# Four stages of a four-layer decoder rebuilt: group norm with gate and projection, a projection loop, logits, and row lists

### Which function is being tuned?

```python
# first layer, self attention, after its scan (4 heads of 64 values)
mean = o.mean(-1, keepdims=True)
var = o.var(-1, keepdims=True)
o = (o - mean) / jnp.sqrt(var + EPS)
o = o.reshape(B, T, Hh * V) * gn_weight + gn_bias
o = o * jax.nn.silu(g)
return o @ W_o.T
...
# second layer, self attention, at its end
y = (yconv + xv * D_skip[None, :, None]) * x2
y = y.transpose(0, 2, 1)
y = y @ out_proj_w.T + u
...
# second layer, feed-forward (third: softmax first, gelu, no gate; first: one shared expert)
logits = xf @ Wr + br
topk_val, topk_idx = jax.lax.top_k(logits, K)          # K = 2 of 8 experts
scores = jax.nn.softmax(topk_val, axis=-1)
h = jnp.einsum('nd,edh->enh', xf, W1) + b1[:, None, :]
a, g = jnp.split(h, 2, axis=-1)
act = jax.nn.silu(a) * g
out_e = jnp.einsum('enh,ehd->end', act, W2) + b2[:, None, :]
...
out = jnp.sum(gathered * scores[:, :, None], axis=1)
```

### Which lines change?

The group norm, gate and projection of the first self attention become one block, `gate_out`, that works in four groups of four batches; the mean is removed from the value weights instead of the values, the gate is held transposed, and the group norm's weight and bias are applied after the transpose. `project_out` is left to the second layer alone, without its copy, unrolled, with three buffers and the product two batches behind the transpose. The logits of all routers are made batch by batch inside the layer norm, with tokens on partitions. In the routed feed-forwards the layer norm writes only the kept tile; the second biases are added to each expert tile's result instead of the stream; `list_rows` makes the row lists in a block of its own, in which the first weights and the first rows are fetched; the weights of the two picks are selected, and spread to `shares`, inside `expert_tiles`. The packs of the routed feed-forwards hold the second biases, and the router's bias, repeated on all partitions.

```diff
 def layer_norm(...)
+        direct = keep is not None and not two_pows
+        xn = None if direct else sb("ln_xn", [T, 4, D])
...
+                        if direct:
+                            v.tensor_scalar(keep[:, b * D:(b + 1) * D], xin, mv[:, 2 * b:2 * b + 1],
+                                            scale[:, b:b + 1], ALU.subtract, ALU.mult).then_inc(ndone.sem, 1)
+                            continue
...
+                    lag = 2
+                    for b in range(B + lag):
+                        if b < B:
+                            turn(b, b % 4)
+                        if per_batch is not None and b >= lag:
+                            if b == lag:
+                                pe.wait_ge(*k["pack_in"].at(32))
+                            pe.wait_ge(*nev.at(b - lag + 1))
+                            per_batch(pe, b - lag)
...
+def logits_of(k, E, w):
+    def logits(pe, b):
+        for c in range(2):
+            last = pe.matmul(k.ps[0:T, 6, b * E:(b + 1) * E], k.XT[:, c, b * T:(b + 1) * T], w[:, c, :], start=(c == 0),
+                             stop=(c == 1))
...
 def router(...)
-                        last = pe.matmul(k.ps[0:E, g % 2, 0:GT], w[:, c, :], k.XT[:, c, g * GT:(g + 1) * GT],
-                                         start=(c == 0), stop=(c == 1))
...
-                    for j in range(GB):
-                        last = pe.transpose(k.ps[0:T, 2 + u, j * E:(j + 1) * E], lt[:, u, j * T:(j + 1) * T],
-                                            k.ident[0:E, 0:E])
...
+                    v.tensor_tensor(lg[:, :, :], of, bias.unsqueeze(1).broadcast_to([T, B, E]), ALU.add)
...
+def list_rows(k, route, consts, ahead):
+            def _(sp):
+                ahead["weights"](sp)
+            def _(g):
+                g.wait_ge(*s["rg_rows"].at(1))
+                ahead["rows"](g)
+            def _(pe):
+                for c in range(4):
+                    pe.wait_ge(*s["rg_hot"].at(c + 1))
+                    for n in range(c * part, (c + 1) * part):
+                        last = pe.matmul(k.ps[0:KT, 6, 0:2 * (most - 1)], place[:, n, :],
+                                         owned[:, n, :, :].rearrange("p w q -> p (w q)"), start=(n == 0),
+                                         stop=(n == picks - 1))
...
 def place_tokens(...)
-                for n in range(PICKS):
-                    ch.link(v.tensor_tensor(hit[:, :, :], slot[:, :, :],
-                                            pick[:, n:n + 1, :].broadcast_to([T, E, B]), ALU.is_equal))
-                    ch.link(v.tensor_tensor(hit[:, :, :], hit[:, :, :], g3, ALU.mult))
-                    ch.link(v.tensor_reduce(route.weight[:, n, :], by_token(hit), AX.X, ALU.add))
...
 def expert_tiles(...)
-                for n in range(PICKS):
-                    for b in range(B):
-                        act.activation(shares[:, n, b, :], k.ident[0:T, 0:T], ACT.Copy,
-                                       scale=route.weight[:, n, b:b + 1])
+                    act.activation(shares[:, bass.ds(t, 1), :].rearrange("p n t -> p (n t)"), k.ident[0:T, 0:T],
+                                   ACT.Copy, scale=route.weight[:, bass.ds(t, 1)])
...
+                    e = expert(mybir.EngineType.DVE, t)
                     v.wait_ge(*s["rg_down"].at(t + 1))
-                    v.tensor_copy(y[:, u, :], k.ps[:, 6 + u, 0:D]).then_inc(s["rg_y"].sem, 1)
+                    v.tensor_tensor(y[:, u, :], k.ps[:, 6 + u, 0:D], b2[:, bass.ds(e * D, D)], ALU.add).then_inc(
+                        s["rg_y"].sem, 1)
...
 def project_out(...)
+                    for c in range(2):
+                        last = pe.transpose(k.ps[:, b % 3, c * T:(c + 1) * T], of[:, b, c * KP:(c + 1) * KP],
+                                            k.ident[0:T, 0:T])
...
+                skewed([(0, turn), (2, product)])
...
 def sub_l0_attn(...)
+                heads = p("wv").rearrange("p (h d) -> p h d", d=D // 4)
+                ch.link(v.tensor_reduce(means[:, :], heads, AX.X, ALU.add))
+                ch.link(v.tensor_scalar(means[:, :], means[:, :], 4.0 / D, None, ALU.mult))
+                v.tensor_tensor(heads, heads, means[:, :].unsqueeze(2).broadcast_to([KP, 8, D // 4]),
+                                ALU.subtract).then_inc(centred.sem, 1)
...
-                        last = tall(n, wg, g, G_, int(what[1]))
+                        last = half(n, wg, g, G_, int(what[1]))
...
+def gate_out(k, name, p, O, gate):
+                def rise(b):
+                    act.wait_ge(*turned.at(b + 1))
+                    act.wait_ge(*gated.at(b - 2))
+                    for c in range(2):
+                        last = act.activation(lift[:, b % 3, c, :], k.ps[:, b % 3, c * T:(c + 1) * T], ACT.Identity,
+                                              bias=p("gn_b")[:, c:c + 1], scale=p("gn_w")[:, c:c + 1])
+                    last.then_inc(lifted.sem, 1)
...
+                skewed([(0, turn), (2, product)])
...
+                def spread(g):
+                    v.wait_ge(*squared.at(g + 1))
+                    ch.link(v.tensor_reduce(var[:, g, :], heads(sq[:, g % 2, :]), AX.X, ALU.add))
...
+                def by_gate(b):
+                    v.wait_ge(*lifted.at(b + 1))
+                    v.wait_ge(*silued.at(b // GB + 1))
+                    v.wait_ge(*done.at(b - 2))
+                    v.tensor_tensor(oT[:, b % 3, :, :], lift[:, b % 3, :, :], gate[:, :, b * T:(b + 1) * T],
+                                    ALU.mult).then_inc(gated.sem, 1)
...
+                spread(0)
+                spread(1)
+                norm(0)
+                skewed([(0, next_group), (0, by_gate), (2, add), (3, look)])
...
-             gn_w=on_rows(w["gn_weight"]), gn_b=on_rows(w["gn_bias"]), wo=by_rows(w["W_o"].T),
+             gn_w=columns(w["gn_weight"]), gn_b=columns(w["gn_bias"]), wo=by_rows(w["W_o"].T),
...
-        small = dict(router=by_rows(w["Wr"]), router_b=w["br"][:, None], b2=w["b2"])
+        small = dict(router=by_rows(w["Wr"]), router_b=on_rows(w["br"]), b2=on_rows(w["b2"]))
...
-        small = dict(router=by_rows(w["w_gate"].T), b2=w["b2"])
+        small = dict(router=by_rows(w["w_gate"].T), b2=on_rows(w["b2"]))
```

More of the change, by code:

```diff
@@ L272, in _, with turn @@
             def _(pe):
[L273 to L280, removed]
+                def turn(b, u):
+                    pe.wait_ge(*ndone.at(b + 1))
+                    pe.wait_ge(*nev.at(b - 3))
+                    for c in range(2):
+                        rows = slice(c * KP, (c + 1) * KP)
+                        of = chunks(keep[:, :], B)[:, b, rows] if direct else xn[:, u, rows]
+                        last = pe.transpose(k.ps[0:KP, u, c * T:(c + 1) * T], of, k.ident[0:T, 0:T])
+                    last.then_inc(ntr.sem, 1)
+                if direct or per_batch is not None:
+                    lag = 2
[7 more added lines that the diff above has]
+                            per_batch(pe, b - lag)
+                else:
+                    with pe.Fori(0, B // 4) as i:
+                        for u in range(4):
+                            turn(4 * i + u, u)
             @block.scalar
@@ L503, in _ @@
                 ch = Chain(v, k["vec_step"])
[L504 to L509, removed]
+                of = chunks(k.ps[0:T, 6, 0:B * E], B)
+                if bias is None:
+                    v.tensor_copy(lg[:, :, :], of)
+                else:
+                    v.tensor_tensor(lg[:, :, :], of, bias.unsqueeze(1).broadcast_to([T, B, E]), ALU.add)
                 ch.link(v.memset(ahead[:, :, :], 0.0))
@@ L569, in _ @@
             def _(pe):
-                def biases(i):
+                pe.wait_ge(*s["gs_copied"].at(1))
+                for q in range(B // 4):
+                    for j in range(4):
+                        last = pe.transpose(k.ps[0:n_g, q, j * T:(j + 1) * T], gs[:, 4 * q + j, :],
+                                            k.ident[0:T, 0:T])
+                    last.then_inc(s["gt_tr"].sem, 1)
+                for i in range(B // 2):
                     b = 2 * i
@@ L577, in biases @@
                     last.then_inc(s["gb_mm"].sem, 1)
[L579 to L600, removed]
             @block.scalar
@@ L610, in _ @@
             def _(v):
-                ch = Chain(v, s["vec_step"])
-                def add(i):
+                v.tensor_copy(gs[:, :, :], g3).then_inc(s["gs_copied"].sem, 1)
+                for i in range(B // 2):
                     b = 2 * i
@@ L672, in sub_ffn @@
     gates = k.tile(ctx, name + "_gates", [T, spec["experts"] * B], F32)
-    layer_norm(k, pack=(tile, dram, lay["_total"]))
+    E = lay["router"][2] // 2 if "router" in lay else None
+    layer_norm(k, pack=(tile, dram, lay["_total"]), per_batch=E and logits_of(k, E, chunks(p("router"), 2)))
     if spec["mode"] == "fixed":
@@ L761, in __init__ @@
         self.rows = k.tile(ctx, "rows", [KT, 2, self.tiles + 1], mybir.dt.int32)
```

(96 more changed lines are left out.)

369 lines of the change are left out of this document (166 added, 203 removed).

### Where does the old version spend its time?

The page is one execution under the profiler, slowest core; times in us unless marked ns, Lnnn a source line. Parts: engine busy times, 40 slices in busy tenths (PEclk is TensorE's granted clock), DMA queues, the critical chain, the costliest instruction groups (busy, mean ns, idle before and its releaser), DMA issues. The chain is left out here.

```text
span 3343.8 us, 57353 instructions
## 1 busy us (share of the span) xinstructions
PE 2799.0 (84%) x18661; PEld 1999.5 (60%) x18662; DVE 1519.8 (45%) x3568; ACT 1294.2 (39%) x3845; POOL 888.0 (27%) x570
## 2 busy tenths in 40 slices
PE   5653899969785989999689977899968998889799
PEld 2352566646454555555379844566637997776466
DVE  5676788840534133333532266665652001653211
ACT  1321677731442113333222221677733332772211
POOL 2351555510001022222113324454521221430000
PEclk8876999979898999999769977999976999898899
DMA  2000100000241010000236620100033555003000
GB/s 100 1 1 1 35 14 14 7 16 12 52 111 31 4 37 15 10 14 7 79 121 236 222 66 7 45 19 18 14 129 104 177 184 165 8 13 107 27 25 22
DMA packets 107205, 189.63 MB, mean 57 GB/s; under 512 B 56020, under 2 KB 81316, under 8 KB 95316
## 3 DMA queue, kind: packets, MB, share of 16 engines
q1 hardware_dynamic: 92834, 162.10, 15.3%
q0 software_dynamic: 6816, 18.62, 1.9%
q10 hardware_dynamic: 7442, 7.47, 0.8%
HBM read 169.46 MB, written 18.71 MB: 56 GB/s over the span
## 5 line engine op out<-in xcount | busy, mean ns | idle before, releaser
L1319 POOL TENSOR_TENSOR L_xattn_p<-L_xattn_p,L_xattn_ri 112x1500 f32<-112x1500 f32 (+1 forms) x192 | 435.8, 2270 | 640.3 <-DVE L_xattn_ri L1577 640.3
L1475 ACT ACTIVATE L_xattn_pT<-ps 125x448 f32<-125x448 f32 (+1 forms) x576 | 254.4, 476 | 371.0 <-PE ps L1393 370.7
L1487 ACT ACTIVATE L_xattn_p<-L_xattn_sa,L_xattn_ng 112x375 f32<-112x375 f32 x512 | 305.0, 598 | 70.4 <-DVE L_xattn_ng L1606 51.7
L1393 PEld LDWEIGHTS ps<-ident,L_xattn_p 112*125 112x125 f32 x1920 | 253.1, 190 | 115.4 <-ACT L_xattn_pT L1475 35.4
L1393 PE MATMUL ps<-ident,L_xattn_p 112*125 112x112 f32 x1920 | 294.7, 284 | 21.2 <-ACT L_xattn_pT L1475 11.3
L979 PEld LDWEIGHTS ps<-L_ffn_xsT,L_ffn_w 128*128 128x128 f32 x2240 | 265.5, 195 | 7.5 <-ACT L_ffn_xsT L1009 2.3
L979 PE MATMUL ps<-L_ffn_xsT,L_ffn_w 128*128 128x128 f32 x2240 | 266.5, 278 | 2.8 <-ACT L_ffn_xsT L1009 2.8
L267 POOL TENSOR_TENSOR ln_rstd<-ln_tmp,half 112x8 f32<-112x8 f32 x26 | 44.3, 1720 | 785.4 <-DVE ln_tmp L220 596.3
L1041 DVE COPY L_ffn_y<-ps 128x256 f32<-128x256 f32 x70 | 29.7, 424 | 374.9 <-PE ps L988 374.9
L988 PE MATMUL ps<-L_ffn_weights,L_ffn_hT 128*128 x840 | 192.9, 380 | 2.1 <-DVE L_ffn_hT L1052 2.1
L278 PE MATMUL ps<-ident,ln_xn 112*128 112x112 f32 x416 | 97.9, 395 | 108.8 <-DVE ln_xn L247 94.3
(11 more groups left out here) (403 smaller groups left out, 5266.5 us busy)
## 6 DMA issues: line engine op xcount, KB each, us to landing
L_ffn_w<-in_L_ffn_experts SPq DMA_DIRECT2D x74, 1024.0 KB, 5.1
L_attn_toeplitz<-L_attn_h SPq DMA_DIRECT2D x4, 3136.0 KB, 22.7
L_xattn_src<-in_ctx SPq DMA_DIRECT2D x32, 281.2 KB, 2.9
L_ffn_weights<-in_L_ffn_experts SPq DMA_DIRECT2D x8, 1028.0 KB, 15.0
L_xattn_src<-in_ctx SPq DMA_DIRECT2D x16, 375.0 KB, 3.0
L_xattn_keys<-in_ctx SPq DMA_DIRECT2D x16, 281.2 KB, 6.7
L_xattn_rows<-in_ctx_rows SPq DMA_DIRECT2D x16, 281.2 KB
L_ffn_weights<-in_L_ffn_experts SPq DMA_DIRECT2D x8, 516.0 KB, 8.5
```

The source lines that it names most:

```text
L1319: g.tensor_tensor(P[:, m % 4, :, :], P[:, m % 4, :, :], ri[:, m % 4, :].unsqueeze(2).broadcast_to([T, W, S2]), ALU.mult).then_inc(s["prob_ ...
L1393: last = pe.transpose(turned(t)[:, j * T:(j + 1) * T], P[:, m % 4, j, kc * KW:(kc + 1) * KW], k.ident[0:T, 0:T])
L1475: act.activation(PT[:, m % 4, kc, :, :].rearrange("p h t -> p (h t)"), turned(t), ACT.Copy).then_inc(s["pt_ev_a"].sem, 1)
L1487: last = act.activation(P[:, n % 4, j, :], at, ACT.Exp, bias=ng[:, n % 4, j:j + 1], scale=-1.0 if mask else 1.0, accum_out=rs[:, n % 4, j: ...
```

### How fast was the old version?

| | us |
|---|---|
| median of 3 runs (3343.55 to 3355.01) | 3351.38 |
| the profiled execution, its own time | 3345.55 |
| its span | 3343.8 |
| PE busy (84%) | 2799.0 |
| VectorE busy (45%) | 1519.8 |
| ScalarE busy (39%) | 1294.2 |
| GpSimd busy (27%) | 888.0 |

### What happened to the run time?

Change in run time: -2.8%.

| | before | after |
|---|---|---|
| median, us | 3347.47 (3341.96 to 3355.01, 4 runs) | 3252.31 (3251.72 to 3257.39, 4 runs) |
| ratio, with its 95% interval | | 0.9718 (0.9693 to 0.9742) |
| the profiled execution, its own time | 3345.55 | 3251.72 |
| its span | 3343.8 | 3249.7 |

A forecast was written before the change was run, and what follows sets the result against it. The prediction took the kernel as one long chain of short stages, each counting in full: first tail -37, second layer's projection -9, two routed feed-forwards -46, first layer's feed-forward -3, sum -95 us, 3256 us, range 3222 to 3294.

The forecast's parts named there:

- the selection of the weights: Routed feed-forwards: selecting the picks' weights leaves the chain, 2 us less in each.
- each stage's own length counts in full: Whole kernel: it is one long chain of short stages, of which the change acts on four.
- the sum of 95: Whole kernel: all terms together take 95 us off, giving 3256 us.
- The logits: Start to ranking, one normalising pass gone, logits between transposes: 7 us less per routed feed-forward, 3 in the first layer's.
- The tail of the first self attention: First self attention's end: two whole-tile passes remain of seven and work overlaps, 41 us instead of 80.
- fill and drain: First self attention's tail: about 10 us on top of VectorE's 30 us.
- centring the value weights: First self attention: taking the mean out of the value weights gives back 1.5 us.
- The projection of the second layer: Second layer's self attention: projection takes about 25 instead of 34 us, 9 us less.
- about 1.4 us per batch: Second layer's projection: PE's time for each batch, from which about 25 us was expected.
- The routed feed-forwards: Two routed feed-forwards: 23 us less each, 46 for both.
- the lists and the fetch together: Routed feed-forwards: lists no longer share VectorE and PE with biases, rows and first weights come early, 14 us less each.
- The way to the other side: Expert tiles: register load delays the second product 1.4 us over 70 tiles; with lower clock near 3360 us; slower 0.03.

### Why was the prediction right, and where its steps were wrong?

**The main cause.** The kernel became 95 us faster (3347.47 to 3252.31) because five stages of a chain got shorter: by 43.6 us in the first self attention, 11.2 in the second layer's self attention, 6.9 in the third's, and 19.9 and 21.8 in the two routed feed-forwards, 103 together. The other stages gave back 9 of these. Two of the parts were undone alone: with the old tail of the first self attention the kernel was 34.6 us slower than with the new one, and with the second biases back among the row lists 19.6 us slower. With the first fetches late its median was 8.4 us higher, which its spread doesn't resolve, but the fetch shows in both stages' traces. The projection loop and the selection of the weights were not undone alone; their shares are read from the traces before and after.

That each stage's own length counts in full held only roughly: the old tail made its stage 45.1 us longer and the kernel 34.6. That the sum of 95 came out is in part luck. The logits fell 15 us short of the 17 that were put down for them, and nearly as much came from elsewhere: 6.6 more in the first self attention, 2.2 in the second layer's, about 4 in lists and fetches, and 6.9 that nobody had counted, less 3.9 that the first cross attention took.

**The tail of the first self attention** was put at 41 us in place of 80, from the count of VectorE's passes. It took 37.5. The mechanism was right: VectorE was busy 23.4 us less and idle 19.4 us less. The size was a little off: VectorE's work was put at 30 us and its records came to 26.0; fill and drain were put at 10, and it stood for 11.5. The 1.5 us for centring the value weights didn't show; the part ahead of the tail was about 1 us shorter than before. The passes that remain are made in quarters, so that the batches' work can begin early; this is hardly a reason, since with all quarters ahead of the first batch the tail took 1.3 us more and the kernel the same.

**The projection of the second layer** was put at 9 us less, by "about 1.4 us per batch" of PE. It was 14.2 less (33.2 to 19.0). The term was mis-sized: no row was given for the 1.4, which is what the recorded durations add up to, 0.36 for two transposes and 1.03 for four products, and these records overlap. From start to start a batch takes 1.06 us. The stage as a whole gained 11.2, the part ahead of the loop being 3 us longer.

**The routed feed-forwards** were put at 23 us less each and gave 19.9 and 21.8. In the second layer's, the lists and the fetch together gave 15.9 us where 14 were expected, and the selection of the weights 2.3 where 2 were. Here the reasons held: the lists no longer take turns with the biases on PE and VectorE (10.7 us), and rows and weights come early (5.2 us).

**The step that failed is the logits.** The prediction let them "ride between the transposes", 7 us less for each routed stage and 3 less for the first layer's feed-forward. From its start to the ranking of the experts the second layer's stage gained 2.2 us, the third's 2.1, and the first layer's lost 2.6. Made batch by batch, a logits product loads 112 columns of tokens to stream 8 columns past them, and a batch takes 1.04 us on PE, 0.87 of them these loads; in the second layer the first one also waits 1.89 us for the constants. They don't ride between the transposes; they are what PE does. And PE does it at the lower level of its clock: the granted clock was 0.50 in all three stages while the logits were made, though PE was busy nearly without a break. Elsewhere in the same kernel, at 1.00, 32 loads of 112 columns with their products took 0.10 us each, so by an estimate four would have taken 0.4 us there. With the logits made apart, for 448 tokens at a time against 8 loaded columns, and the one-pass norm kept, the granted clock was 1.00 for these products and the kernel took 3238.76 us, 13.5 less than with the change as it was made. That the joining cost this time is shown; how it divides between the loads and the clock isn't.

The Trainium skill, page "TensorE: Matmul & The Clock Gate", section "LDWEIGHTS (loading the stationary operand)", says that the time of a load goes by the columns loaded and not by the rows; its formula gives an estimate of 93 ns for 112 columns. The trace agrees where the granted clock was 1.00, with 0.10 us for each load of 112 columns and its product, and not at 0.50, where the logits' four loads took 0.87 us.

**What the prediction didn't see.** The one-pass layer norm also holds in the third layer's self attention, since that norm keeps its output: 6.9 us less there, and with two passes put back in that stage alone the stage took 149.2 us in place of 143.0. And the first cross attention took 3.9 us more with the same code, at a lower granted clock in its first 50 us; whether the shorter stage ahead of it is the cause was not settled.

**The way to the other side** was a register load ahead of each tile's addition that delays the second product by 1.4 us, 70 times; no row or run gives that price. It didn't come: tiles and gather took 228.6 us before and 229.2 after, and 227.3 where a plain copy took the place of the load and the addition. PE was busy through all of the 5.5 us of a tile, so whatever the load takes is hidden behind it.

### What carries over to other kernels?

In a chain of short stages, price each stage by the engine that holds it and then count what the other engines wait for: of the 42.8 us saved in the first tail, nearly half was time in which VectorE had stood. Before work is moved between other work "for free", ask which operand it makes stationary: loading 112 columns to stream 8 cost 13.5 us over three stages, against loading 8 to stream 448. Look up the granted clock of both forms too, before their records are compared. And where a helper gets a faster path, list all of its callers before summing.

### What did the runs show of the hardware?

A busy PE isn't always granted the upper clock. While the logits were made batch by batch, loading 112 columns and streaming 8, PE was busy for 15.9 of 16.65 us in the second layer and for all of 16.8 in the first, and the granted clock stayed at 0.50. In the row lists, loading 128 columns and streaming 72, it was busy for 13.9 us at 0.50. But 32 products that load 112 columns and stream 64, behind other products, ran at 1.00, and so did the logits' products that load 8 and stream 448.

Recorded durations of short instructions on PE overlap: 0.36 and 1.03 us alternate at a period of 1.06, so a sum of durations put the loop a third too long.

A fetch of 128 rows by numbers took 3.9 us from its issue to the first transpose when the weights' transfers had been asked for 23 us before, and 7.3 us when two transfers of 1 MB were issued 0.2 us ahead of it. The Trainium skill, page "DMA: Bandwidth & Descriptors", section "Queues, rings and completion order", says that each DMA engine goes round-robin, packet by packet, between the queues that have work for it. The trace's longer fetch fits that, but no run here separates it from other reasons.

The old and the new tail of the first self attention both show 96 instructions on PE. Where they were spread over 80.3 us the granted clock was 0.62 of full speed and they took 29.3 us; pressed into 37.5 us they had 0.77 and took 21.3. So where other engines' work was taken away, PE's own got shorter too. It went the other way in the stage behind, which began at a lower clock than before, and no run shows what PE's share was worth in the tail, where VectorE and not PE was the longest.
